# Transposes moved to two banks of y, right behind the bands

**Trace summary.** One profiled execution on the slowest core, in us unless ns is written; L12 is line 12 of the kernel. 1 busy time (PEld: TensorE's weight loads), 2 busy tenths in 40 slices (PEclk: granted clock), 3 DMA queues, 4 the chain that ended last, 5 costly groups with the idle time before them and its releaser, 6 DMA issues.

```text
span 1878.5 us, 61792 instructions
## 1 busy us (share of the span) xinstructions
PE 1823.7 (97%) x21212; PEld 1653.7 (88%) x21212; DVE 1567.1 (83%) x3283; ACT 1411.7 (75%) x2563; POOL 1468.1 (78%) x1448
## 2 busy tenths in 40 slices
PE   1899999999999999999999999999999999999997
PEld 1799999999999999999999999999999999999996
DVE  6888888888888888888888888888888888888865
ACT  1777777777777777777777777777777777777774
POOL 4778878788888788878788778788787788887883
PEclk9999999999999999999999999999999999999999
DMA  7366666666666666666666666666666666666733
GB/s 243 118 227 228 231 227 221 220 231 234 225 223 222 229 234 222 224 222 231 234 220 223 222 234 223 231 224 221 234 225 219 232 223 234 222 221 221 236 119 138
DMA packets 237433, 411.80 MB, mean 219 GB/s; under 512 B 7648, under 2 KB 237280, under 8 KB 237408
## 3 DMA queue, kind: packets, MB, share of 16 engines
q1 hardware_dynamic: 237408, 411.47, 64.9%
HBM read 205.92 MB, written 205.52 MB: 219 GB/s over the span
## 4 chain that ended last, share of the span: by engine, by line
PE 97%; DVE 2%; ACT 0%; SPq 0%; issue 0%; POOL 0%; DMA 0%; DVEq 0%; ACTq 0%; POOLq 0%
PE f_bank L812 11%; PE y_bank L812 10%; PE f_bank L814 10%; PE f_bank L813 10%; PE y_bank L814 10%; PE y_bank L813 9%; PE odd_bank L876 7%; PE odd_bank L878 7%; PE even_bank L876 7%; PE even_bank L878 6%; PE even_bank L863 5%; PE odd_bank L863 5%; DVE stats L591 1%; PE small_bank L830 1%; PE small_bank L836 0%
## 5 line engine op out<-in xcount | busy, mean ns | idle before, releaser
L344 POOL TENSOR_TENSOR x_lo<-x_ring,x_hi 128x448 fp32r<-128x448 f32 x896 | 945.8, 1066 | 350.6 <-ACT x_hi L461 344.2
L745 DVE SCALAR_TENSOR_TENSOR x_ring<-y_bank,bfuse,x_ring 128x448 f32 (+3 forms) x1024 | 574.1, 623 | 81.0 <-PE y_bank L814 76.6
L591 DVE BATCH_NORM_STATS2 stats<-x_ring 128x6 f32 (+1 forms) x896 | 508.1, 613 | 2.4 <-DMA x_ring<-in_x_dram 2.3
L461 ACT ACTIVATE x_hi<-x_ring 128x448 fp32r (+1 forms) x896 | 486.9, 569 | 0.0
L812 PE MATMUL f_bank<-x_hi,wn_hi 128*128 128x448 f32 (+1 forms) x896 | 347.6, 388 | 6.1 <-POOL wn_lo L368 4.8
L812 PE MATMUL y_bank<-o_hi,wfuse_hi 128*128 128x448 f32 x898 | 347.7, 387 | 2.5 <-DVE o_lo L733 1.4
L474 ACT ACTIVATE f_all<-f_bank,bias_f,f_scale 128x448 f32<-128x448 f32 x224 | 162.2, 724 | 248.0 <-PE f_bank L814 185.3
L814 PE MATMUL f_bank<-x_hi,wn_lo 128*128 128x448 f32 (+1 forms) x896 | 329.4, 368 | 0.0
L813 PE MATMUL f_bank<-x_lo,wn_hi 128*128 128x448 f32 (+1 forms) x896 | 329.2, 367 | 0.0
L814 PE MATMUL y_bank<-o_hi,wfuse_lo 128*128 128x448 f32 x898 | 327.2, 364 | 0.0
L813 PE MATMUL y_bank<-o_lo,wfuse_hi 128*128 128x448 f32 x898 | 323.5, 360 | 0.0
(11 more groups left out here) (111 smaller groups left out, 2928.4 us busy)
## 6 DMA issues: line engine op xcount, KB each, us to landing
x_ring<-in_x_dram SPq DMA_DIRECT2D x224, 896.0 KB, 6.1
out_dram<-x_ring SPq DMA_DIRECT2D x224, 896.0 KB, 4.5
wconv_raw<-in_L_conv_W_conv_dram SPq DMA_DIRECT2D x1, 256.0 KB
wfuse_raw<-in_L_conv_W_fuse_dram SPq DMA_DIRECT2D x1, 128.0 KB
bfuse<-in_L_conv_b_fuse_dram SPq DMA_DIRECT2D x2, 0.5 KB
taps_row<-in_L_conv_wck_dram SPq DMA_DIRECT2D x2, 0.0 KB
taps_row<-in_L_conv_bck_dram SPq DMA_DIRECT2D x2, 0.0 KB
bconv<-in_L_conv_b_conv_dram SPq DMA_DIRECT2D x1, 0.5 KB
```

The costliest lines, as they stand in the source:

```text
L344: pool.tensor_tensor(x_lo[:, s, t, 0:CHUNK], x_ring[:, t, bass.ds(at, CHUNK)], x_hi[:, s, t, 0:CHUNK].bitcast(F32), ALU.subtract).then_inc ...
L461: nc.scalar.activation(x_hi[:, slot_of(j), t, 0:CHUNK], x_ring[:, t, bass.ds(at, CHUNK)], ACT.Copy).then_inc(xh_ready, 1)
L591: ins = nc.vector.bn_stats(stats[:, t, bass.ds(BN * k, BN)], x_ring[:, t, bass.ds(at, CHUNK)])
L745: ins = nc.vector.scalar_tensor_tensor(xs, y_bank[t][:, lo:hi], bfuse[:, t % 2:t % 2 + 1], xs, ALU.add, ALU.add)
```

**Old kernel.**

- median of 3 runs: 1880.56 us (1880.06 to 1880.63)
- the profiled execution: 1880.23 us, its span 1878.5 us
- TensorE matmuls busy: 1823.7 us (97%)
- TensorE weight loads busy: 1653.7 us (88%)
- VectorE busy: 1567.1 us (83%)
- ScalarE busy: 1411.7 us (75%)
- GpSimd busy: 1468.1 us (78%)
- share of TensorE in the chain that ended last: 97%
- granted TensorE clock, mean: 0.999

**Reference program.**

```python
x = x + _L0_conv_ref(_gn(x), ...)
...
f = relu(einsum('nchw,oc->nohw', x, W_conv) + b_conv)      # 512 -> 128 channels
g = relu(x.mean((2, 3)) @ W_conv.T + b_conv)
kern1 = ((g[:, :, None] * wk + bk) * wck + bck)            # 5x5 taps for each image and channel
kern2 = ((g[:, :, None] * wk2 + bk2) * wck2 + bck2)        # 3x3 taps, dilation 2
o1 = _dw_conv(f, kern1, dil=1, pad=2)
o2 = _dw_conv(f, kern2, dil=2, pad=2)
y1 = einsum('nchw,oc->nohw', o1, W_fuse) + b_fuse          # 128 -> 256 channels
y2 = einsum('nchw,oc->nohw', o2, W_fuse) + b_fuse
return concatenate([y1, y2], axis=1)
```

**Modification.** The transposes write into the first two banks of y instead of the banks of the bands, and they stand right behind the bands in TensorE's order; the convolution and the fuse follow. Their wait for the banks is on the y of the group before having been added, and the fuse waits for the copies of the strips before it writes these banks. The orders of the other three engines are changed with it, and the small matmuls, the root and the weights of the norm move to other places.

```diff
--- before.py
+++ after.py
@@ -145,13 +145,11 @@
         bias_f = sb("bias_f", [P, 1])
         gain = sb("gain", [P, 1])
 
-
         even_bank = bank("even_bank")
         odd_bank = bank("odd_bank")
         f_bank = bank("f_bank")
         y_bank = [bank(f"y_bank{t}") for t in range(CT)]
         small_bank = bank("small_bank")
-        band_bank = (even_bank, odd_bank)
 
         grp = small_bank[:, 0:2 * CT].rearrange("p (t s) -> p t s", s=2)
         dev_var, dev_small, var, std, newton1, newton2, newton3 = [
@@ -164,7 +162,8 @@
             return b[:, 0:2 * BAND].rearrange("p (k n) -> p k n", k=2)
 
         def strip_columns(s):
-            return band_bank[s][:, :].bitcast(F16)[:, 0:COLS * CM]
+
+            return y_bank[s][:, :].bitcast(F16)[:, 0:COLS * CM]
 
         first_loaded = [sem(f"first_loaded{k}") for k in range(GROUPS)]
         x_loaded = sem("x_loaded")
@@ -371,19 +370,17 @@
             def step(n, j, kind, here, there):
                 m, jm = later(n, j, 3)
                 at = (there if j + 3 >= GROUPS else here) + jm * CHUNK
+                if exists(kind, j, 3):
+                    rest_of_x(m, jm, at, (0,))
                 if j == NORM_AT + 1 and kind > 0:
                     norm_weights(n + 1)
-                    rest_of_x(m, jm, at, (0, 1))
-                    rest_of_weights(n + 1)
-                    rest_of_x(m, jm, at, (2,))
-                elif exists(kind, j, 3):
-                    rest_of_x(m, jm, at, (0, 1, 2))
+                if exists(kind, j, 3):
+                    rest_of_x(m, jm, at, (1, 2, 3))
                 if exists(kind, j, 2):
                     rest_of_f(*later(n, j, 2))
-                if exists(kind, j, 3):
-                    rest_of_x(m, jm, at, (3,))
-                if exists(kind, j, 2):
                     rest_of_gf(*later(n, j, 2))
+                if j == NORM_AT + 1 and kind > 0:
+                    rest_of_weights(n + 1)
 
             def image(n, kind):
                 here, there = pool.snap(half_of(n)), pool.snap(half_of(n + 1))
@@ -497,38 +494,34 @@
 
             def step(n, j, kind, here, there):
                 g = group_no(n, j)
-
-                act.wait_ge(even_done, g + 1)
-                round_band(even_bank, EVEN)
-                act.wait_ge(odd_done, g + 1)
-                round_band(odd_bank, ODD)
                 m, jm = later(n, j, 3)
                 at = (there if j + 3 >= GROUPS else here) + jm * CHUNK
                 rounds = exists(kind, j, 3)
+
+                act.wait_ge(even_done, g + 1)
+                round_band(even_bank, EVEN)
+                if j == NORM_AT + 1 and kind > 0:
+                    root(n + 1)
                 if rounds:
                     if j + 3 >= GROUPS:
                         act.wait_ge(x_loaded, loaded(m, jm))
-                    round_x(jm, at, (0, 1))
+                    round_x(jm, at, (0,))
+                act.wait_ge(odd_done, g + 1)
+                round_band(odd_bank, ODD)
+                if exists(kind, j, 1):
+                    keep_strip(*later(n, j, 1))
+                if rounds:
+                    round_x(jm, at, (1, 2, 3))
                 if exists(kind, j, 2):
                     make_f(*later(n, j, 2))
                 if j == NORM_AT + 1 and kind > 0:
                     round_weights(n + 1)
-                if exists(kind, j, 1):
-                    keep_strip(*later(n, j, 1))
-                if rounds:
-                    round_x(jm, at, (2,))
                 if exists(kind, j, 2):
                     round_f(*later(n, j, 2))
+                    make_gf(*later(n, j, 2))
+                    round_gf(*later(n, j, 2))
                 if j == NORM_AT and kind > 0:
                     square_deviations(n + 1)
-                if exists(kind, j, 2):
-                    make_gf(*later(n, j, 2))
-                if rounds:
-                    round_x(jm, at, (3,))
-                if exists(kind, j, 2):
-                    round_gf(*later(n, j, 2))
-                if j == NORM_AT and kind > 0:
-                    root(n + 1)
 
             def image(n, kind):
                 here, there = act.snap(half_of(n)), act.snap(half_of(n + 1))
@@ -752,28 +745,30 @@
                 m, c = later(n, j, GROUPS + STATS_AHEAD)
                 counts = exists(kind, j, GROUPS + STATS_AHEAD)
                 at = (here if j + STATS_AHEAD >= GROUPS else there) + c * CHUNK
-                rest_of_band(even_bank, EVEN, half_no(g, EVEN))
                 if counts:
                     dve.wait_ge(x_loaded, loaded(m, c))
                     if c > 0:
-                        channel_stats(at, c, (0,))
+                        channel_stats(at, c, (0, 1))
+                if j == NORM_AT + 1 and kind > 0:
+                    norm_variance(n + 1)
+                rest_of_band(even_bank, EVEN, half_no(g, EVEN))
+                if j == NORM_AT + 1 and kind > 0:
+                    norm_factors(n + 1)
+                if exists(kind, j, 1):
+                    keep_strip(*later(n, j, 1))
                 rest_of_band(odd_bank, ODD, half_no(g, ODD))
                 if counts:
-                    ins = channel_stats(at, c, (1, 2, 3) if c > 0 else range(CT))
+                    ins = channel_stats(at, c, (2, 3) if c > 0 else range(CT))
                     if c == GROUPS - 1:
                         ins.then_inc(stats_done, 1)
                 if j == NORM_AT and kind > 0:
                     norm_channels(n + 1)
                 if j == NORM_AT + 2 and kind > 0:
                     norm_biases(n + 1)
-                if exists(kind, j, 1):
-                    keep_strip(*later(n, j, 1))
                 if j == NORM_AT and kind > 0:
+                    add_y(g, (0, 1), here + j * CHUNK - SEAM)
                     norm_deviations(n + 1)
-                    add_y(g, (0, 1), here + j * CHUNK - SEAM)
-                    norm_variance(n + 1)
                     add_y(g, (2, 3), here + j * CHUNK - SEAM)
-                    norm_factors(n + 1)
                 elif j == 0:
                     add_y(g, range(CT), here, there + HW - SEAM)
                 else:
@@ -857,7 +852,7 @@
                 for s in range(STRIPS):
                     if not isinstance(g, int) or g > 0:
 
-                        pe.wait_ge(ol_ready, half_no(g - 1, s))
+                        pe.wait_ge(y_added, Y_START + y_no(g - 2, s))
                     to = strip_columns(s)
                     for q in range(COLS):
                         ins = nc.tensor.transpose(
@@ -895,29 +890,33 @@
                 half_bands(odd_v, slot_of(j), 0, True, (0, BAND_ROWS), True, False)
                 half_bands(odd_v, slot_of(j), 1, False, (0, BAND_ROWS), False, True).then_inc(odd_done, 1)
 
-            def fuse(g, norm=None):
+            def fuse(g, norm=None, strips=True):
                 pe.wait_ge(ol_ready, half_no(g, ODD))
                 for t in range(CT):
+                    if strips and t < STRIPS:
+
+                        pe.wait_ge((ft0_ready, ft1_ready)[t], g + 2)
 
                     pe.wait_ge(y_added, Y_START + y_no(g, t) - CT)
                     h = t % 2
                     m = [o[:, t // 2, :, :].rearrange("p s n -> p (s n)") for o in (o_hi, o_lo)]
                     three(y_bank[t][:, 0:CHUNK], (wfuse_hi[:, h, :], wfuse_lo[:, h, :]), m,
                           True, True).then_inc(y_done, 1)
-                    if t == 0 and norm is not None:
+                    if t == 1 and norm is not None:
                         average_channels(norm)
-                if norm is not None:
-                    average_deviations(norm)
 
             def step(n, j, kind):
                 norm = j == NORM_AT and kind > 0
+
                 even_band(n, j)
+                if j == NORM_AT + 1 and kind > 0:
+                    average_deviations(n + 1)
                 odd_band(n, j)
+                if exists(kind, j, 1):
+                    transposes(*later(n, j, 1))
                 if exists(kind, j, 2):
                     conv_in(*later(n, j, 2))
-                if exists(kind, j, 1):
-                    transposes(*later(n, j, 1))
-                fuse(group_no(n, j), norm=n + 1 if norm else None)
+                fuse(group_no(n, j), norm=n + 1 if norm else None, strips=exists(kind, j, 1))
 
             def image(n, kind):
                 for j in range(GROUPS):
@@ -928,8 +927,8 @@
             conv_in(0, 0)
             conv_in(0, 1)
             pe.wait_ge(ident16_ready, 1)
+            pe.wait_ge(wfuse_ready, 1)
             transposes(0, 0)
-            pe.wait_ge(wfuse_ready, 1)
             pe.wait_ge(bands_ready, 1)
             pe.wait_ge(seam_zeroed, 2)
             with pe.Fori(0, N - 2) as n:
```

**Forecast.** TensorE, busy 97% of the span, was taken to bound the kernel. 1880.6 - 20.7 (entries into the fuse) + 6 (waiting) = about 1866 us, a little less for the norm matmuls: 1864 us, range 1853 to 1882 us.

**Effect.** The changed kernel takes 1869.47 us (median of 4 runs, 1869.36 to 1870.11) against 1880.43 us before (1880.06 to 1880.63 in the same comparison). The span of the profiled execution fell from 1878.5 to 1867.7 us; the mean granted clock is 0.998 (0.999 before).

The account below looks back on a forecast made before the run.

Parts of the forecast that it names:

- the waiting it added: In one of each image's two normalisation groups, GpSimd makes remaining weights behind the terms: about 0.2 us wait, 31 x 0.2 = 6 us.
- one entry from f16 into fp32 less per group: At the fuse's start, entry from f16 goes away: 23 ns x 898 = 20.7 us saved.
- about 0.7 us in hand: Plain groups: terms chain of 3.57 us, perhaps 4.0 with handoffs, within about 4.78 us, leaving some 0.7 us.
- the forecast's way to a slower kernel: Handoffs and GpSimd queueing make terms late in all 224 groups, 0.2 us each: 45 us, ending at 1905 us; slower: chance 0.12.
- A little less: Where TensorE's order of the norm matmuls is looser, a little time recovered: from about 1866 to 1864 us.

**Why the prediction was right.**

It had 1864 us with a range of 1853 to 1882 us, and 1869.47 us was measured. Direction and mechanism held; the gain of 11.0 us is two thirds of the 16.4 us forecast. What it had too small was the waiting it added: 6 us were forecast and 16 us came. The norm's matmuls gave back 6.7 us where 2 were expected, and that this hid part of the error is luck.

**The main cause: one entry from f16 into fp32 less per group.** Before, TensorE went from f16 bands to the fp32 convolution, to f16 transposes and to the fp32 fuse. Now it goes from bands and transposes straight through convolution and fuse. Behind the short f16 matmuls, the first fp32 matmul is followed by its successor after 0.28 us instead of 0.20 us. The forecast took 20.7 us for this, from 387 ns against 364 ns of the opening and closing matmuls of the fuse. An image's seven groups are worked through in seven steps, numbered here as places 0 to 6; places 1, 2 and 6 have no work but the plain one. The steps in these three places fell by 0.088, 0.100 and 0.085 us, of which 0.077 to 0.090 us fell away in the fuse itself; 224 x 0.091 = 20.4 us. A single unused f16 matmul of 96 columns put back between convolution and fuse made the plain step 0.13 us longer (0.04 us for itself) and the kernel 1889.52 us; behind the transposes it made it 0.03 to 0.07 us longer, with 1876.30 us.

**Why an entry costs.** The forecast left this open. With 448 columns in place of 96, the unused matmul and the first fuse matmul took 0.41 us together, twice the usual 0.20 us, so nothing was added for the entry. And behind the norm's small matmuls, which are fp32 with 8 columns, the first fuse matmul is followed by its successor after 0.29 us too. So the price is on a short matmul ahead and not on changing the kind of data. An fp32 weight load that isn't hidden fits it: the second matmul starts 0.01 to 0.02 us after its 0.19 us load has ended. That the load is the cause is inferred, since no run varied it, and 0.19 - 0.04 = 0.15 us would be uncovered behind a matmul of 0.04 us, where 0.08 us show. The trace has 0.19 us for an fp32 load and 0.10 us for an f16 load. The Trainium skill, "TensorE: Matmul & The Clock Gate", section "Weight-path perf modes — Fast Weight Load (FWL) and DoubleRow", says that the fast weight load is on for 128 weights whose type is not FP32 and measured about twice as fast. This trace agrees with the ratio; no run here shows that the mode is the reason.

**The terms in time.** The terms, the f16 parts of f and its product with the gain, must be made before the transposes turn them. The forecast gave the plain groups about 0.7 us in hand. They have less: the last term comes 0.40 us ahead of the transposes, of which some 0.15 us is the handoff seen where TensorE did wait, so 0.25 us is left. It held there, and the forecast's way to a slower kernel, terms late by 0.2 us in every group and 1905 us, did not open. But the group that begins an image has an even band that is 0.43 us shorter (0.71 instead of 1.15 us), since its matmuls cover two rows there instead of four. The deadline is earlier by that much, and TensorE waits 0.16 us, 31 x 0.16 = 5 us. The forecast missed this term. With the last term cut there to 4 of its 14 blocks, on top of the short weights of the next paragraph, the kernel took 1853.58 us against 1858.44 us, and the wait was gone.

**The weights behind the terms.** The forecast had TensorE wait 0.2 us per image for the low part of the norm's weights, 6 us. It was the right wait with the wrong size: GpSimd makes the low part of the weights in 1.27 us behind the terms, and the step in place 5 is 8.328 - 8.095 + 0.091 = 0.32 us longer than it should be, 10 us in all. With 8 of 128 columns of them the kernel took 1858.44 us, 11.0 us less.

**The norm's matmuls.** "A little less" was expected, 2 us by the forecast's numbers. The two steps with them, places 3 and 4, fell by 0.510 - 0.112 = 0.40 us together, of which 2 x 0.09 us are the saved entries. The other 0.22 us, 6.7 us in all, come from the channel averages: the first tile of the fuse, ahead of their small matmuls, had taken 0.88 us where three matmuls and an entry make 0.69 us, since TensorE waited for VectorE, and the small matmuls themselves fell from 0.24 to 0.14 us; those of the deviations, now between the bands, rose from 0.14 to 0.22 us. Putting them back where they stood, with VectorE's new order kept, cost 18.0 us, 0.58 us per image, of which 0.46 us are a wait for the deviations, which then come late. So the new places on TensorE and the new order on VectorE can't be credited apart.

The sum is -20.4 - 6.7 + 10.0 + 5.1 = -12.0 us, and the very first step of the kernel got 1.1 us longer (10.90 to 12.03 us between the first two even bands), which makes -10.9 us; measured are -11.0 us. The kernel with both of GpSimd's late parts cut short checks it from the other side: 1880.43 - 20.4 - 6.7 = 1853.3 us, and 1854.1 us with its first step, which is still 0.8 us longer than before; it took 1853.58 us. As the two times were taken in different comparisons, the agreement is good to about 1 us and no better.

**What to carry to other kernels.**

Where one engine never rests, look at the order of its kinds of work: a short matmul ahead of an fp32 one cost 0.08 us here, and a long one nothing, so stages of long fp32 matmuls put side by side pay that once. Then recompute every deadline the new order moves, group by group: the shortest group and the one with extra work miss it first, and a mean slack says nothing about them. A producer queue that carries both urgent and rare work needs its rare work placed by its own deadline, not behind the urgent work of the same step.

**What the runs showed of the hardware.**

TensorE's waits of 0.16 and 0.31 us hardly appear as idle time of its matmuls in these traces. The PE line reads 97% before and after. TensorE's list of waits has 4.8 us for `wn_lo`, the low part of the norm's weights, all from one wait at the start, although the weights cost 11.0 us over the run. A record of a transpose lasts 0.22 us while its successor starts 0.056 us after it, so the records ahead cover most of a wait: of the 0.31 us for the weights 0.12 us are left between two records, and of the 0.16 us for the terms nothing. The weight loads show more, under another name:

```profile
PEld f_bank L807 <- issue: 8.9, 30, 0.3
```

These are 30 of the 31 waits for the weights, 0.3 us each, put down to "issue" and not to GpSimd. Distances from start to start show each wait in full. The Trainium skill, "Perfetto Trace Analysis", section "Identifying the Most-Contended Engine", says that the busy share of matmuls is not a good measure of how close a kernel is to the roofline, and names that of the weight loads among the better ones. This case agrees: the share of the matmuls stood at 97% while 11.0 us went, and that of the weight loads rose from 88% to 90% of the span.

The recorded start of an fp32 matmul behind an f16 one is early too. Behind the long unused matmul it stands 0.04 us after that one's start, before that one can have streamed its 448 columns; its own record is then 0.53 us long. Only the distance over both told what the entry cost.
